# Local transformer: another order of each engine's work in both phases of a step, and other PSUM banks

**Profile.** The page is one execution under the profiler, slowest core; times in us unless marked ns, Lnnn a source line. Parts: engine busy times, 40 slices in busy tenths (PEclk is TensorE's granted clock), DMA queues, the critical chain, the costliest instruction groups (busy, mean ns, idle before and its releaser), DMA issues. The chain is left out here.

```text
span 2869.6 us, 83614 instructions
## 1 busy us (share of the span) xinstructions
PE 2268.1 (79%) x36376; PEld 1561.0 (54%) x36376; DVE 1962.0 (68%) x4359; ACT 1265.5 (44%) x2309; POOL 1080.3 (38%) x834
## 2 busy tenths in 40 slices
PE   6924938545698989898999999999999898689172
PEld 3523824333366666666666666666666666545162
DVE  4451225575899798978898889898889898454311
ACT  2402304342365556555555555555555555234030
POOL 0013050000465555555455545554555555200314
PEclk9956958866899999999999999999999999889586
DMA  7002010000011021112111211121111111200022
GB/s 250 37 7 60 24 39 2 1 0 2 26 32 34 26 58 33 34 32 58 32 35 32 58 32 36 32 58 32 36 32 29 31 36 32 77 31 1 18 66 58
DMA packets 71859, 110.86 MB, mean 39 GB/s; under 512 B 11394, under 2 KB 56712, under 8 KB 64966
## 3 DMA queue, kind: packets, MB, share of 16 engines
q1 hardware_dynamic: 67398, 97.88, 12.3%
q0 software_dynamic: 4096, 7.63, 0.9%
HBM read 42.29 MB, written 16.78 MB: 21 GB/s over the span
## 5 line engine op out<-in xcount | busy, mean ns | idle before, releaser
L2567 POOL TENSOR_TENSOR mem<-mem 128x512 f32<-128x512 f32 x384 | 517.5, 1359 | 370.7 <-DVE mem L2134 370.7
L1859 PE MATMUL ps<-mem 128*128 128x512 f32 x768 | 399.7, 620 | 5.0 <-DVE mem L2134 1.3
L2388 ACT ACTIVATE mem<-ps 128x512 f32<-128x512 f32 x384 | 227.7, 599 | 216.0 <-PE ps L1859 162.6
L2574 POOL TENSOR_TENSOR mem<-mem 128x1024 f32<-128x1024 f32 x96 | 182.1, 1897 | 323.5 <-DVE mem L2176 323.5
L2129 DVE TENSOR_TENSOR mem<-ps,mem 128x512 f32<-128x512 f32 x384 | 257.8, 671 | 56.8 <-ACT mem L2388 56.8
L2409 ACT ACTIVATE mem<-ps 128x512 f32<-128x512 f32 x384 | 217.2, 605 | 114.3 <-PE ps L1880 112.9
L2134 DVE TENSOR_TENSOR mem<-ps,mem 128x512 f32<-128x512 f32 x384 | 260.8, 679 | 0.0
L1941 PEld LDWEIGHTS ps<-mem 64*64 64x64 f32 x12288 | 195.5, 136 | 101.2 <-issue 99.4
L2141 DVE TENSOR_REDUCE mem<-mem 128x16 f32<-128x1024 f32 x192 | 231.7, 1207 | 0.0
L1941 PE MATMUL ps<-mem 64*64 64x32 f32 x12288 | 207.0, 221 | 27.2 <-issue 18.3
L2580 POOL TENSOR_TENSOR mem<-mem 128x1024 f32<-128x1024 f32 x96 | 182.3, 1899 | 117.8 <-DVE mem L2203 117.2
(11 more groups left out here) (281 smaller groups left out, 4255.0 us busy)
## 6 DMA issues: line engine op xcount, KB each, us to landing
mem<-mem SPq DMA_DIRECT2D x48, 768.0 KB, 5.9
mem<-in_Wqkv SPq DMA_DIRECT2D x6, 1536.0 KB, 7.4
mem<-mem SPq DMA_DIRECT2D x36, 256.0 KB, 3.5
x<-mem SPq DMA_DIRECT2D x10, 512.0 KB, 6.6
mem<-x SPq DMA_DIRECT2D x16, 320.0 KB, 5.7
y<-mem SPq DMA_DIRECT2D x16, 320.0 KB, 2.5
mem<-in_W12T SPq DMA_DIRECT2D x8, 512.0 KB, 7.1
mem<-in_L3W SPq DMA_DIRECT2D x16, 256.0 KB, 5.5
```

What stands on the lines that cost most here:

```text
L1859: e.matmul(self.K.ps[:, o, :], self.columns(u, bb), self.K.l2[l % 2]["Wqkv"][:, 512 * i:512 * i + 512], start=True, stop=True, skip_group_ ...
L2388: e.activation(self.SQ[:, 512 * j:512 * j + 512], self.K.ps[:, self.ROTATE[i], :], ACT.Square).then_inc(s("squared"), 1)
L2567: e.tensor_tensor(t1[:, cols], t1[:, cols], self.T2[:, cols], ALU.add).then_inc(s("rotated"), 1)
```

**Old kernel.**

- median of 3 runs: 2875.2 us (2866.82 to 2877.59)
- profiled execution: 2871.44 us, span 2869.6 us
- mean granted TensorE clock: 0.891
- PE (matmul) busy: 2268.1 us, 79%
- DVE busy: 1962.0 us, 68%
- ACT busy: 1265.5 us, 44%
- POOL busy: 1080.3 us, 38%
- DMA: 110.86 MB, mean 39 GB/s

**Reference program.**

```python
def attn_layer(x, Wqkv, qs, ksc, Wo):              # 16 heads of 64, windows of 32
    q, k, v = jnp.split(x @ Wqkv, 3, -1)           # each then split into heads
    q = l2norm(q) * qs
    k = l2norm(k) * ksc
    q = q * cos * scale + rotate_half(q) * sin * scale
    k = k * cos * inv + rotate_half(k) * sin * inv
    out = local_attention(q, k, v)                 # softmax over a window and the one before it
    return out @ Wo

def ffn_layer(x, g, bln, W1, b1, W2, b2):
    xn = (x - mu) / jnp.sqrt(var + 1e-05) * g + bln
    a, gate = jnp.split(xn @ W1 + b1, 2, -1)
    return a * jax.nn.gelu(gate, approximate=False) @ W2 + b2

for i in range(6):
    x = attn_layer(shift_tokens(x), Wqkv[i], q_scale[i], k_scale[i], Wo[i]) + x
    x = ffn_layer(shift_tokens(x), ln_g[i], ln_b[i], W1[i], b1[i], W2[i], b2[i]) + x
```

**Change tried.** All instructions stay. Each engine issues its work of a step in another order: on TensorE the side work of the half 0 comes ahead of the transposes of P, the fourth rotation ahead of the feature transposes, and the four value products of the half 1 are spread; on VectorE the projection's sum comes ahead of the last rotation and the norm of the feed-forward part ahead of the softmax sum; on ScalarE the exponential comes ahead of the weighed outputs; GpSimd's padding goes to the end of its step. The slots of the side work (BESIDE tables) move with it. PSUM banks are dealt out anew, but for those of the rotations, of the scores and of the shift. GpSimd's part of the diff is left out below.

```diff
--- before.py
+++ after.py
@@ -1636,18 +1636,18 @@
     NG = 2 * NU
     NF = 2 * DEPTH
     CHUNKS = (128, 128, 85)
-    ROTATE, FEATURE, VALUES, SCORES = (1, 0, 2, 5), (7, 3, 1, 0), (1, 5, 7, 6), (3, 2)
-    TURN_P, WEIGH, PROJECT, TURN_X, SHIFT, TURN = (5, 6), (6, 5), 4, (6, 4), 5, (0, 4)
-    GATES, UP, DOWN = (0, 7, 3, 3, 7, 2), (3, 4, 7, 7, 3, 4), (7, 0)
+    ROTATE, FEATURE, VALUES, SCORES = (1, 0, 2, 5), (7, 3, 0, 1), (3, 6, 1, 4), (3, 2)
+    TURN_P, WEIGH, PROJECT, TURN_X, SHIFT, TURN = (4, 6), (6, 4), 6, (1, 7), 5, (7, 3)
+    GATES, UP, DOWN = (1, 7, 4, 4, 3, 6), (7, 3, 7, 5, 3, 4), (7, 6)
     BESIDE_PE = {(1, 2): (("shift", 0),), (1, 8): (("turn", 0),), (2, 0): (("turn", 1),), (2, 1): (("gates", 0),),
-                 (3, 3): (("up", 0), ("up", 1)), (3, 4): (("up", 2),), (3, 7): (("down", 0),), (4, 1): (("turn_x", 0),),
-                 (5, 0): (("gates", 1),), (5, 1): (("up", 3),), (5, 2): (("up", 4),), (5, 5): (("up", 5),),
-                 (5, 6): (("down", 1),), (5, 7): (("turn_x", 1),)}
-    BESIDE_DVE = {(1, 0): (("stats", 0),), (1, 3): (("norm", 0),), (3, 1): (("gate", 0),), (4, 0): (("down", 0),),
-                  (5, 2): (("gate", 1),), (5, 3): (("down", 1),)}
-    BESIDE_ACT = {(1, 0): (("shift", 0), ("guess", 0)), (2, 1): (("turn", 0),), (2, 2): (("turn", 1),),
-                  (2, 4): (("gelu", 0),), (4, 3): (("turn_x", 0),), (4, 5): (("gelu", 1),), (6, 0): (("turn_x", 1),)}
-    BESIDE_POOL = {(0, 1): (("kept", 0),), (4, 0): (("tables", 0),)}
+                 (3, 1): (("up", 0),), (3, 4): (("up", 1), ("up", 2)), (3, 7): (("down", 0),), (4, 2): (("turn_x", 0),),
+                 (4, 3): (("gates", 1),), (5, 0): (("up", 3),), (5, 3): (("up", 4),), (5, 5): (("up", 5),),
+                 (5, 6): (("down", 1),), (5, 8): (("turn_x", 1),)}
+    BESIDE_DVE = {(1, 0): (("stats", 0),), (1, 1): (("norm", 0),), (3, 0): (("gate", 0),), (3, 3): (("down", 0),),
+                  (5, 1): (("gate", 1),), (5, 2): (("down", 1),)}
+    BESIDE_ACT = {(1, 0): (("shift", 0),), (1, 1): (("guess", 0),), (1, 2): (("turn", 0),), (1, 3): (("turn", 1),),
+                  (2, 1): (("gelu", 0),), (4, 2): (("turn_x", 0),), (4, 3): (("gelu", 1),), (6, 0): (("turn_x", 1),)}
+    BESIDE_POOL = {(0, 0): (("kept", 0),), (5, 0): (("tables", 0),)}
     TOTALS = dict(cleared=4, kept=16, x_normed=NT, x_turned=2 * NF, x_cols=4 * NF, tables=6 * DEPTH, qk=4 * NG, squared=4 * NG,
                   clamped=NG, guessed=NG, mlp_variance=NF, mlp_guessed=NF,
                   rotated_half=4 * NG, rotated=4 * NG, square_sums=2 * NG, q_unit=NG, k_unit=NG, by_feature=4 * NG,
@@ -1732,12 +1732,13 @@
             hl, w = divmod(g, 8)
             this, last, turned, placed, more = g < self.NG, g >= 1, g + 3 < self.NG, g + 2 < self.NG, g < self.NG and u + 1 < self.NU
             if half == 0:
+                if this:
+                    self.pe_beside(e, hl, w, 0)
                 if last:
                     self.pe_turn_p(e, g - 1, 0)
                     self.pe_turn_p(e, g - 1, 1)
                 if this:
                     self.pe_scores(e, g)
-                    self.pe_beside(e, hl, w, 0)
                 if turned:
                     self.pe_rotate(e, g + 3, 0)
                     self.pe_rotate(e, g + 3, 1)
@@ -1745,16 +1746,19 @@
                     self.pe_weigh(e, g - 1)
                 if turned:
                     self.pe_rotate(e, g + 3, 2)
+                    self.pe_rotate(e, g + 3, 3)
                 if placed:
                     self.pe_by_feature(e, g + 2, 0)
-                if turned:
-                    self.pe_rotate(e, g + 3, 3)
+                if this:
+                    self.pe_beside(e, hl, w, 1)
                 if placed:
                     self.pe_by_feature(e, g + 2, 1)
                 if this:
-                    self.pe_beside(e, hl, w, 1)
+                    self.pe_beside(e, hl, w, 2)
                 if last:
                     self.pe_project(e, u - 1)
+                if this:
+                    self.pe_beside(e, hl, w, 3)
                 if placed:
                     self.pe_by_feature(e, g + 2, 2)
                     self.pe_by_feature(e, g + 2, 3)
@@ -1769,38 +1773,40 @@
                     self.pe_beside(e, hl, w, 1)
                 if turned:
                     self.pe_rotate(e, g + 3, 0)
+                if more:
+                    self.pe_values(e, u + 1, 0)
                 if this:
                     self.pe_beside(e, hl, w, 2)
                 if turned:
                     self.pe_rotate(e, g + 3, 1)
                 if last:
                     self.pe_weigh(e, g - 1)
+                if this:
+                    self.pe_beside(e, hl, w, 3)
                 if turned:
                     self.pe_rotate(e, g + 3, 2)
-                if this:
-                    self.pe_beside(e, hl, w, 3)
-                if more:
-                    self.pe_values(e, u + 1, 0)
                 if this:
                     self.pe_beside(e, hl, w, 4)
                 if more:
                     self.pe_values(e, u + 1, 1)
-                    self.pe_values(e, u + 1, 2)
-                    self.pe_values(e, u + 1, 3)
-                if turned:
-                    self.pe_rotate(e, g + 3, 3)
                 if this:
                     self.pe_beside(e, hl, w, 5)
                 if placed:
                     self.pe_by_feature(e, g + 2, 0)
+                if more:
+                    self.pe_values(e, u + 1, 2)
+                if placed:
                     self.pe_by_feature(e, g + 2, 1)
+                if turned:
+                    self.pe_rotate(e, g + 3, 3)
                 if this:
                     self.pe_beside(e, hl, w, 6)
+                if more:
+                    self.pe_values(e, u + 1, 3)
+                if this:
+                    self.pe_beside(e, hl, w, 7)
                 if placed:
                     self.pe_by_feature(e, g + 2, 2)
-                if this:
-                    self.pe_beside(e, hl, w, 7)
-                if placed:
                     self.pe_by_feature(e, g + 2, 3)
                 if this:
                     self.pe_beside(e, hl, w, 8)
@@ -2045,46 +2051,48 @@
                 if last:
                     self.v_turned_p(e, g - 1)
                 if this:
-                    self.v_beside(e, hl, w, 0)
                     self.v_scores(e, g, 0)
                     self.v_scores(e, g, 1)
-                if placed:
-                    self.v_unit(e, g + 2)
-                if turned:
-                    self.v_rotate(e, g + 3, 0)
-                    self.v_rotate(e, g + 3, 1)
-                if this:
-                    self.v_normalise(e, g)
-                if turned:
-                    self.v_rotate(e, g + 3, 2)
-                    self.v_rotate(e, g + 3, 3)
-                if last:
-                    self.v_project(e, u - 1)
-            else:
-                if this:
-                    self.v_scores(e, g, 0)
-                if last:
-                    self.v_turned_p(e, g - 1)
-                if this:
-                    self.v_scores(e, g, 1)
-                    self.v_beside(e, hl, w, 0)
                 if turned:
                     self.v_rotate(e, g + 3, 0)
                 if placed:
                     self.v_unit(e, g + 2)
-                if this:
-                    self.v_beside(e, hl, w, 1)
                 if turned:
                     self.v_rotate(e, g + 3, 1)
                 if this:
-                    self.v_beside(e, hl, w, 2)
                     self.v_normalise(e, g)
                 if turned:
                     self.v_rotate(e, g + 3, 2)
-                if this:
-                    self.v_beside(e, hl, w, 3)
+                if last:
+                    self.v_project(e, u - 1)
                 if turned:
                     self.v_rotate(e, g + 3, 3)
+            else:
+                if this:
+                    self.v_scores(e, g, 0)
+                if last:
+                    self.v_turned_p(e, g - 1)
+                if this:
+                    self.v_scores(e, g, 1)
+                if turned:
+                    self.v_rotate(e, g + 3, 0)
+                if placed:
+                    self.v_unit(e, g + 2)
+                if this:
+                    self.v_beside(e, hl, w, 0)
+                if turned:
+                    self.v_rotate(e, g + 3, 1)
+                if this:
+                    self.v_beside(e, hl, w, 1)
+                    self.v_normalise(e, g)
+                if turned:
+                    self.v_rotate(e, g + 3, 2)
+                if this:
+                    self.v_beside(e, hl, w, 2)
+                if turned:
+                    self.v_rotate(e, g + 3, 3)
+                if this:
+                    self.v_beside(e, hl, w, 3)
         f = self.NF - 1
         self.v_stats(e, f)
         self.v_norm(e, f)
@@ -2293,32 +2301,30 @@
                     self.a_guess(e, g + 2)
```

(52 more changed lines are left out.)

**After the run.** New time over old: 0.9745, so faster.

The changed kernel takes 2800.0 us (2795.0 to 2802.7) against 2873.9 us (2866.8 to 2877.6) before: a ratio of 0.9745 (95% interval 0.9725 to 0.9765), 74 us less. The profiled execution has a span of 2798.4 us, where it was 2869.6 us, at a mean granted clock of 0.893 (0.891).

A forecast was written before the change was run, and what follows sets the result against it. TensorE, busy 1464 of 1600 us in the local transformer, was taken to set the pace. Gains of 60 us there, about 65 in all, less 15 for new bank neighbours, gave 50 us less: 2825 us, range 2765 to 2890.

The forecast's parts named there:

- TensorE sets the pace, and only its standing time can be won: Local transformer, 900 to 2500 us: TensorE's 1464 busy us stay; only the 136 us in which it stands can go.
- The norm ahead of the softmax sum: Transposes of the normalised rows wait 38.1 us for the norm; run earlier, it should be in time, gaining 30 us.
- The transposes of P out of bank 5: They wait 31.1 us for the fourth rotation sharing bank 5; moving them to banks 4 and 6 gains 25 us.
- The GELU banks: Scores wait 12.6 us for GELU outputs in their banks; GELU comes earlier, but ahead of two feature evictions: nothing net.
- New neighbours of the value products: Value products share bank 3 with scores, bank 6 with the weighing, 48 times each: 0.3 us per unit, 15 us lost.
- The sum: Whole kernel: about 65 us gained less 15 us charged gives 50 us less, 2825 us.
- The way to the other side: VectorE falls behind; value products and scores wait 1 to 2 us per unit, some 80 us: 2915 us; slower 0.19.

**Why the prediction was right, and where its sizes were not.**

The main cause of the 74 us is that TensorE, which sets the pace, stands less: in the same work of the local transformer it stood 136 us before and 95 us after, and that stage became 62.5 us shorter. No single move did it. Three groups of moves were shown by runs: the place of the norm (14 to 23 us), the bank of the transposes of P (15.5 us in the new order), and the places of the second half of the feed-forward part (18 us in the old order).

- **TensorE sets the pace, and only its standing time can be won.** Right for the larger part: 41 of the 62.5 us are standing time. The busy time, which the forecast took as fixed, fell by 22 us as well, in part through missing records and in part through the clock; the shares were not parted. The other engines issued the same work. GpSimd was even busier in the stage (955 us instead of 905), VectorE less (1430 us instead of 1462), 18 us of it in the norm.

- **The norm ahead of the softmax sum: 30 us forecast.** Half to three quarters of it. Moved alone in the old kernel it gave 14 us (2858.7 against 2872.4 us), because the next wait for the same transposes, for a feature eviction in their bank, took 21.4 us. Put back in the new kernel it cost 23 us; there these transposes go to the banks of the first two feature transposes instead of the last, and no wait for a feature eviction is listed. The 38.1 us of the list were an upper bound: the softmax sum that now comes behind the norm releases the next transposes of P later, and they wait 24.4 us for it. What the forecast had not seen is that the norm's own work would shrink from 41.4 to 23.5 us in the new place (38.7 us when put back, 34.7 us when moved alone). The traces show why: its instructions took 333 ns with GpSimd standing and 1152 ns beside a GpSimd instruction, and in the new order none is beside one.

- **The transposes of P out of bank 5: 25 us forecast.** They shared that bank with the fourth of a step's rotations and waited for it. It cost 15.5 us when only these transposes were put back, although the wait came back with 42.1 us: most of it runs while the softmax product, which they need anyhow, is still on its way. With the weighing put back in bank 5 as well the cost was 38 us. That the weighing's bank is worth 22 us more in the new order was not in the forecast. Most of it is that fourth rotation, which now follows the weighing closely and waits for its eviction: 18 us by the starts of the products, hidden in what counts as busy time. With that rotation in its old place this wait went, but the feature transposes then waited 11.4 us for VectorE, and the kernel was still 35 us slower. What the new banks are worth in the old order was not tried, so the 22 us are a loss that the new order avoids, and not shown to be a gain over the kernel before.

- **The GELU banks: nothing net forecast.** Right for the banks alone (ratio 0.9985, 0.9965 to 1.0006), wrong for the steps: steps 3 to 5 of each block of eight became 36 us shorter, the largest share of the gain. The step that failed was to take TensorE's list as the whole price of a stretch. In these steps three waits lay one behind the other: scores for GELU, transposes of P for a softmax product that GpSimd did after its tables, and VectorE for the last up product (57.3 us for all up products on VectorE's list, 19.7 us after). Taking away the first alone made one step 15.7 us shorter and the next 11.1 us longer; the first, the tables and the up product together gave 18 us in the old kernel (2853.3 against 2871.0 us), with nothing else changed. The tables and the up product without the banks were not tried, and the rest of these 36 us was not taken apart further.

- **New neighbours of the value products: 15 us charged.** The waits exist, and are larger: the value products waited 5.9 us before and 29.0 us after. Only 9.8 us of it is the bank shared with the scores, for which the charge was worked out. The other 19.2 us are for the weighing's eviction, but in four places only and not in each of 48 units: there ScalarE had stood about 8 us for a DMA (32.6 us in all, 2.8 us before), since it now takes the first value products earlier than the shifted values of the unit before have landed. The forecast did not have this wait. No run moved that eviction back. The exponential's place ahead of the weighed outputs is not to blame: undone, the time stayed at 2799.4 us.

- **The sum: 50 us, measured 74.** That the sum came this near is in part luck, as its terms erred both ways. The norm fell short of its term by 7 to 16 us and the bank of the transposes of P by 9.5; the second half of the feed-forward part brought some 18 that were booked as zero. From the last step on the kernel is 8.5 us faster and stayed so to within 4 us in all reversals; the exponential put back took 3.9 us of it in one profile, and the cause of the rest was not tried. These pieces make 56 to 65 of the 74 us, roughly, since they were measured partly in the old order and partly in the new.

- **The way to the other side**, waits of 1 to 2 us in every unit as VectorE falls behind, did not come: the longest sum of a new wait is 24.4 us in 95 steps. VectorE did less waiting, too.

**What to carry to other kernels.**

Take a wait on a list as the upper bound of what its removal gives: look up which condition of the same instruction would come true next and when, for that is where it will wait then (42.1 us of a wait cost 15.5 us here). But don't take the list as complete: many short waits can hide in busy time, and the starts of the instructions show them (0.3 to 0.4 us in each of 46 units, 18 us, here). Before a reader of a DMA is moved forward, look up when the DMA lands at its latest, and not only at its median (12.0 and 5.8 us here). Measure steps by a mark that both kernels have, such as the first score product, and set them side by side; that showed at once that half of the gain, 36 us, lay in steps 3 to 5, where TensorE's listed waits had been 28 us. Moves that are worth nothing alone may be worth something together, when one wait hides behind another (0 and 18 us here), so a bank, an order and a third engine's turn may have to be changed at once.

**What the runs showed of the hardware that was not expected.**

After a long wait of TensorE its granted clock fell, and the work behind the wait ran slower. In the kernel before, in one norm step, TensorE stood from 1503.4 to 1507.3 us; in the 8 us behind, the granted clock was 0.57 on average (columns as in the two stretches above):

```profile
1504.00:1508.00 4.00, 0.66 (x4) 0.42 (x4) 4.00 (x10) 1.70 (x4) 2.68 (x2) 1.00 0.00 0
1508.00:1516.00 8.00, 6.36 (x144) 4.85 (x145) 5.15 (x12) 1.62 (x4) 1.27 (x1) 0.57 0.02 4
```

The same eight transposes of P took 1.94 us there and 1.09 us a step later (start, us, operation, idle before):

```profile
1509.64 1.94 PE L1918 MATMUL ps<-mem 128*128 128x128 f32 x8 [1.66 <-DVE mem L2134]
...
1530.66 1.09 PE L1918 MATMUL ps<-mem 128*128 128x128 f32 x8
```

So a wait of 3.9 us also lengthened what followed it, and part of what the norm's place gives back is clock: the stage's mean went from 0.97 to 0.98, it was 0.98 too with the norm moved alone in the old kernel, and 0.97 again with the norm put back in the new one. The Trainium skill (TensorE: Matmul & The Clock Gate, section What's actually happening) says that the engine has a clock of 1.2 and one of 2.4 GHz and that activity gives the higher one; the two stretches agree, with a mean of 0.57 close to the lower level (half of the higher) and 1.00 at the higher.

VectorE's work took longer beside GpSimd's: in the kernel before, the 22 instructions of the norm that ran while a GpSimd instruction ran took 1152 ns on average, the other 66 took 333 ns.

TensorE's busy time is no fixed amount of work. With the weighing in bank 5, four rotation products took 2.29 us instead of 1.98 at the same work, because they waited inside for a bank. In steps 4 and 5 of one block the busy time was 37.6 us before and 36.2 us after, at a granted clock of 1.00 in both; the matmuls are the same, though two mask records are missing after. The Trainium skill (Trainium Kernel Development and Optimization, section Performance Expectations) calls matmul busy time a bad metric for how close a kernel is to its roofline, because matmuls are pipelined; no run here measures that distance.
